# Transformer layer on eight cores: first operands loaded as f32 and cast on chip, and four local reorderings

## What was changed

- K's weights and chunk 0 of x (six pieces of 1 MB) are read as f32 by SyncE's queue into six buffers `first`, and cast to bf16 by VectorE (three) and ScalarE (three). GpSimd's queue begins with V's weights, once the third piece has landed; before, it held everything in this order.
- The scores of step 2 are put behind the first step's share of projections.
- V's weight sums of the second group move from step 14 to step 17 of slot 3.
- The six `wdx` pieces are loaded earlier, three of them released by the end of the product m1, not m6, and each beside every second `wd` piece; three of them have other places.
- For three of the last four tiles ScalarE normalises all four column blocks; before, VectorE had the fourth.

```diff
+FIRST = (("w", 0), ("x", 0, 0), ("x", 0, 1), ("w", 1), ("x", 1, 0), ("x", 1, 1))
@@ last_loads
-        order.insert(order.index(extra - PIECES + k) + 1, extra + k)
+        beside = extra - 2 * PIECES + 2 * k + 1 if k < 3 else extra - PIECES + 2 * (k - 3) + 1
+        order.insert(order.index(beside) + 1, extra + k)
@@ Mem
+        first_at = (*(r3 + 8192 * j for j in range(5)), r4 + 18432)
+        self.first = [at(o, f"first{j}", [128, HC // 2, 256], F32) for j, o in enumerate(first_at)]
...
-                    for j, o in enumerate((w0, w0 + 4096, w0 + 8192, w0 + 12288, r1 + 65536, r1 + 69632))]
+                    for j, o in enumerate((r1 + 65536, r1 + 69632, r1 + 73728, w0, w0 + 4096, w0 + 8192))]
...
+    def first_place(self, j):
+
+        if FIRST[j][0] == "w":
+            return self.wq[0][:, 8 * FIRST[j][1]:8 * FIRST[j][1] + 8, :]
+        return self.x[0][:, FIRST[j][1], FIRST[j][2]]
@@ pe_plain
-            t.wait_ge(S.first_in[2 * kh + th], FIRST_IN[2 * kh + th])
+            if th == 0:
+                t.wait_ge(S.first_cast_v, 2 * kh + 1)
+                t.wait_ge(S.first_cast_a, kh + 1)
+            elif kh == 0:
+                t.wait_ge(S.first_cast_v, 2)
+            else:
+                t.wait_ge(S.first_cast_a, 3)
@@ pe_program
-            if n + 2 < ahead:
+            if 0 < n < ahead - 2:
                 pe_scores(t, S, M, n + 2, exact)
             while bundles and spent < fill_target(n):
                 spent += next(fill)
+            if n == 0 and ahead > 2:
+                pe_scores(t, S, M, 2, exact)
@@ act_last_norm
-    for k in range(3):
+    for k in range(4 if tt < 3 else 3):
@@ act_program
+    for j in (1, 3, 5):
+        a.wait_ge(S.first_in[j], 16)
+        a.copy(out=M.first_place(j), in_=M.first[j][:]).then_inc(S.first_cast_a, 1)
@@ dve_weight_sums
     if kind == "K" and pair == 0:
-        for q in range(4):
-            v.wait_ge(S.first_in[q], FIRST_IN[q])
+        v.wait_ge(S.first_cast_v, 1)
+        v.wait_ge(S.first_cast_a, 2)
@@ dve_finish_last
+        if tt < 3:
+            continue
         v.wait_ge(S.l_sum, 4 * tt + 4)
         v.tensor_scalar(out=buf[:, 1536:2048], in0=buf[:, 1536:2048], scalar1=T[:, 11:12],
                         scalar2=rstd, op0=ALU.subtract, op1=ALU.mult).then_inc(S.l_done, 1)
@@ dve_program
+    for j in (0, 2, 4):
+        v.wait_ge(S.first_in[j], 16)
+        v.tensor_copy(out=M.first_place(j), in_=M.first[j][:]).then_inc(S.first_cast_v, 1)
...
-            if s == PAIR_SLOTS - 1 and i in (10, 14):
+            if s == PAIR_SLOTS - 1 and i in (10, 17):
@@ pool_first (removed; its calls went through GpSimd's queue)
-        g.dma_start(out=M.wq[0][:, rows, :], in_=M.d_wqkv[0, 0, :, rows, :]
-                    ).then_inc(S.first_in[2 * kh], 16)
-        for th in range(2):
-            g.dma_start(out=M.x[0][:, kh, th], in_=M.d_x[0, 0, kh, th]
-                        ).then_inc(S.first_in[2 * kh + th], 16)
@@ pool_program
-    pool_first(g, S, M)
+    g.wait_ge(S.first_in[2], 16)
@@ sp_wd_load
-        y.wait_ge(S.down_done, product_end(ch, "m6"))
+        y.wait_ge(S.down_done, product_end(ch, "m1" if piece < 3 else "m6"))
@@ sp_first (new)
+    src = (M.d_wqkv[0, 0, :, 8 * FIRST[j][1]:8 * FIRST[j][1] + 8, :] if FIRST[j][0] == "w"
+           else M.d_x[0, 0, FIRST[j][1], FIRST[j][2]])
+    y.dma_start(out=M.first[j][:], in_=src).then_inc(S.first_in[j], 16)
@@ sp_program
+    for j in range(len(FIRST)):
+        sp_first(y, S, M, j)
```

More of the change, by code:

```diff
@@ L62 @@
 TURNED_RING = 4
-FIRST_IN = (32, 16, 32, 16)
+FIRST = (("w", 0), ("x", 0, 0), ("x", 0, 1), ("w", 1), ("x", 1, 0), ("x", 1, 1))
 def slot_bundles(s):
@@ L319 @@
 ONE = """
-    consts plain_done plain_evac proj_done act_read dve_read x_sum w_sum w_part scores_done exp_done pv_done rcp_done ctx_evac deq_part deq_done
+    consts first_cast_v first_cast_a plain_done plain_evac proj_done act_read dve_read x_sum w_sum w_part scores_done exp_done pv_done rcp_done ctx_evac deq_part deq_done
     max_scores max_read max_step nm_done nrow_out nrow_in ok_part ok_done ok_sum flag_done
@@ L328 @@
 """.split()
-SEVERAL = {"ctx_stored": TURNED_RING, "pk_in": CODE_RING, "wt_stored": 2, "ctxt_in": CTXT_RING, "xr_in": OUT_RING, "h1_stored": OUT_RING, "h1t_stored": 2, "h1t_in": 1, "wraw_in": 2, "t_in": 1, "t_stored": 1, "wd_in": WD_RING, "out_last": 2, "wdx_in": 1}
+SEVERAL = {"ctx_stored": TURNED_RING, "pk_in": CODE_RING, "wt_stored": 2, "ctxt_in": CTXT_RING, "xr_in": OUT_RING, "h1_stored": OUT_RING, "h1t_stored": 2, "h1t_in": 1, "wraw_in": 2, "t_in": 1, "t_stored": 1, "wd_in": WD_RING, "out_last": 2, "first_in": len(FIRST), "wdx_in": 1}
 POOL_ONE = "bias_in wk_in wv_in wq_in".split()
-POOL_SEVERAL = {"x_in": 2, "first_in": 4, "wp_in": 4, "res_in": 3, "out_stored": 2}
+POOL_SEVERAL = {"x_in": 2, "wp_in": 4, "res_in": 3, "out_stored": 2}
 Sems = collections.namedtuple("Sems", [*ONE, *SEVERAL, *POOL_ONE, *POOL_SEVERAL])
@@ L1100, in act_program @@
     r = TILES - 1
-    a.wait_ge(S.l_norm, 12)
-    a.wait_ge(S.l_done, 4)
+    a.wait_ge(S.l_norm, 15)
+    a.wait_ge(S.l_done, 1)
     a.dma_start(out=M.d_out[r * 128:(r + 1) * 128, 1024:2048],
@@ L1724, in dve_program @@
 def dve_program(v, S, M, exact):
+    for j in (0, 2, 4):
+        v.wait_ge(S.first_in[j], 16)
+        v.tensor_copy(out=M.first_place(j), in_=M.first[j][:]).then_inc(S.first_cast_v, 1)
+    v.wait_ge(S.first_cast_a, 3)
+    v.wait_ge(S.first_cast_v, 3)
     for j in range(2):
@@ L1805, in dve_program @@
         beside = dve_down(v, S, M, ch, exact)
-def pool_first(g, S, M):
-    for kh in range(2):
-        rows = slice(8 * kh, 8 * kh + 8)
-        g.dma_start(out=M.wq[0][:, rows, :], in_=M.d_wqkv[0, 0, :, rows, :]
-                    ).then_inc(S.first_in[2 * kh], 16)
-        for th in range(2):
-            g.dma_start(out=M.x[0][:, kh, th], in_=M.d_x[0, 0, kh, th]
-                        ).then_inc(S.first_in[2 * kh + th], 16)
 def pool_x(g, S, M, gc):
@@ L2090, in sp_wd_load, with sp_first @@
     y.dma_start(out=M.wd[b][:, 0:units], in_=src).then_inc(S.wd_in[b], 16)
+def sp_first(y, S, M, j):
+    src = (M.d_wqkv[0, 0, :, 8 * FIRST[j][1]:8 * FIRST[j][1] + 8, :] if FIRST[j][0] == "w"
+           else M.d_x[0, 0, FIRST[j][1], FIRST[j][2]])
+    y.dma_start(out=M.first[j][:], in_=src).then_inc(S.first_in[j], 16)
 def sp_program(y, S, M, exact):
+    for j in range(len(FIRST)):
+        sp_first(y, S, M, j)
     if not exact:
@@ L2169, in sp_program @@
         cols = slice(0, 2048 if tt < 3 else 1024)
-        y.wait_ge(S.l_norm, 3 * tt + (3 if tt < 3 else 2))
-        if tt < 3:
-            y.wait_ge(S.l_done, tt + 1)
+        y.wait_ge(S.l_norm, 4 * tt + (4 if tt < 3 else 2))
         y.dma_start(out=M.d_out[r * 128:(r + 1) * 128, cols],
```

## What the kernel has to compute

```python
x = jnp.transpose(query, (1, 0, 2)).reshape(sq * b, h)      # 4 x 4096 tokens, h = 2048, f32
mixed = x @ Wqkv.T                                          # 16 heads of 128
...
attn = softmax(einsum('gqd,gkd->gqk', q, k) * norm)
ctx = einsum('gqk,gkd->gqd', attn, v)
x = layernorm(x + (ctx @ Wproj.T + bproj))
gate_up = einsum('bsh,oh->bso', x, dequant_fp4(gate_up_packed, scales))   # 2 x 5632 rows
hh = silu(gate) * up
y = einsum('bsi,hi->bsh', hh, dequant_fp4(down_packed, scales))
y = y / sqrt(mean(y * y) + 1e-6)
out = layernorm(x + y)
```

## Baseline

| | us |
|---|---|
| median of 3 executions | 3805.67 (3803.6 to 3808.15) |
| the profiled execution, its own time | 3806.78 |
| span of its slowest core (core 2), first to last instruction | 3805.2 |
| spans of the eight cores | 3795.7 to 3805.2 |
| TensorE matmul busy | 3750.8 (99%) |
| VectorE busy | 2421.0 (64%) |
| ScalarE busy | 1431.2 (38%) |
| share of TensorE in the chain that ended last | 93% |

### One profiled run, no edit

The page is one execution under the profiler, slowest core; times in us unless marked ns, Lnnn a source line. Parts: engine busy times, 40 slices in busy tenths (PEclk is TensorE's granted clock), DMA queues, the critical chain, the costliest instruction groups (busy, mean ns, idle before and its releaser), DMA issues.

```text
span 3805.2 us, 83145 instructions; the slowest of 8 cores (3795.7 to 3805.2 us)
## 1 busy us (share of the span) xinstructions
PE 3750.8 (99%) x31393; PEld 2432.2 (64%) x31393; DVE 2421.0 (64%) x4361; ACT 1431.2 (38%) x1735; POOL 221.8 (6%) x421
## 2 busy tenths in 40 slices
PE   7999999999999999999999999999999999999998
PEld 5888888887788888888754444444444444444443
DVE  3466666666776666767336778876604687666328
ACT  0255555556555555566862221211110111112000
POOL 1100000000000000000000000000001010000002
PEclk9999999999999999999999999999999999999999
DMA  8868677686776766767755567732357433222566
GB/s 137 134 126 149 135 138 152 125 160 125 160 149 133 148 130 138 157 143 154 143 126 178 187 217 261 258 119 104 107 166 232 149 133 128 84 88 94 158 208 211
DMA packets 380571, 574.86 MB, mean 151 GB/s; under 512 B 186000, under 2 KB 264848, under 8 KB 360592
## 3 DMA queue, kind: packets, MB, share of 16 engines
q1 hardware_dynamic: 330496, 364.45, 31.2%
q0 software_dynamic: 46080, 183.52, 28.1%
q10 hardware_dynamic: 3600, 21.50, 1.4%
HBM read 584.06 MB, written 138.41 MB: 190 GB/s over the span
## 4 chain that ended last, share of the span: by engine, by line
PE 93%; DMA 2%; DVE 2%; ACT 2%; issue 1%; POOL 0%; DVEq 0%; ACTq 0%; POOLq 0%; SPq 0%
PE pJ L641 14%; PE pS L789 14%; PE pC L734 11%; PE pS L715 10%; PE pJ L651 10%; PE pC L789 8%; PE pS L877 6%; PE pJ L789 6%; PE pJ L757 6%; PE pC L877 3%; PE pJ L877 3%; ACT P L982 2%; DMA x<-xc 1%; DMA wd<-wdt_scr 1%; PE pS L782 0%
## 5 line engine op out<-in xcount | busy, mean ns | idle before, releaser
L982 ACT ACTIVATE P<-pS 128x1024 bf16<-128x1024 f32 x1024 | 1036.2, 1026 | 487.0 <-PE pS L715 479.5
L734 PE MATMUL pC<-V,P 128*128 128x129 bf16 x8192 | 633.1, 220 | 3.4 <-DVE ctxg L1261 3.1
L715 PE MATMUL pS<-Q,K 128*128 128x512 bf16 x2048 | 609.4, 379 | 2.8 <-ACT P L982 2.3
L734 PEld LDWEIGHTS pC<-V,P 128*128 128x128 bf16 x8192 | 534.0, 98 | 35.0 <-issue 6.5
L641 PE MATMUL pJ<-x,wq 128*128 128x256 bf16 x2256 | 327.8, 274 | 4.2 <-DMA x<-xc 2.8
L641 PEld LDWEIGHTS pJ<-x,wq 128*128 128x128 bf16 x2256 | 213.2, 98 | 79.4 <-issue 6.4
L1828 POOL DMA_DIRECT2D x<-xc x260 | 138.5, 535 | 1655.9 <-PE pJ L651 1597.3
L1042 ACT ACTIVATE slo<-tu 128x512 bf16<-128x512 f32 x88 | 55.4, 630 | 477.5 <-DVE tu L1452 477.5
L651 PEld LDWEIGHTS pJ<-wq,x 128*128 128x128 bf16 x3024 | 196.4, 98 | 45.6
L641 PE MATMUL pJ<-xs,ws 128*128 128x256 bf16 x1504 | 222.0, 273 | 2.3 <-DVE V L1180 1.4
L651 PE MATMUL pJ<-wq,x 128*128 128x128 bf16 x3024 | 224.0, 219 | 0.0
(11 more groups left out here) (213 smaller groups left out, 5512.3 us busy)
## 6 DMA issues: line engine op xcount, KB each, us to landing
x<-xc POOLq DMA_DIRECT2D x264, 512.0 KB, 7.3
wraw<-wraw_scr SPq DMA_DIRECT2D x88, 1024.0 KB, 4.8
wraw_scr<-bits SPq DMA_DIRECT2D x88, 512.0 KB, 5.0
wd<-wdt_scr SPq DMA_DIRECT2D x75, 512.0 KB, 5.1
wd<-wdn_scr SPq DMA_DIRECT2D x60, 512.0 KB, 4.4
wdn_scr<-bits SPq DMA_DIRECT2D x44, 512.0 KB, 5.4
wt<-wdn_scr SPq DMA_DIRECT2D x44, 512.0 KB, 7.0
wdt_scr<-wt SPq DMA_DIRECT2D x44, 512.0 KB, 9.2
```

Of the source, the lines that this page charges most:

```text
L715: mm = t.matmul(M.pS[n % 2][:, h * 512:(h + 1) * 512], M.K[s % 2][:, l, kt * 128:(kt + 1) * 128], M.Q[s % 2][:, l, qc * 512:(qc + 1) * 512 ...
L734: mm = t.matmul(M.pC[:, o:o + 129], M.P[n % 3][:, h * 512 + qt * 128:h * 512 + (qt + 1) * 128], M.V[s % 2][:, 2 * p + h, l, :], start=(p = ...
L982: a.activation(out=M.P[n % 3][:], in_=M.pS[n % 2][:], func=AF.Exp, bias=0.0, scale=NORM).then_inc(S.exp_done, 1)
```

## Measured

New time over old: 1.0036, so close to no change.

The kernel did not become faster: it took 1.0036 times the kernel before, 95% interval 1.0018 to 1.0053, where 0.998 was forecast. The changed kernel has one such execution, the profiled one: 3812.3 us beside 3806.8 us.

A forecast was written before the change was run, and what follows sets the result against it. TensorE is busy 99% of the span, so only its idle stretches can be saved: 2.0 + 2.7 + 2.3 + 1.4 = 8.4 us gives 3797.3 us; with a little coming back as other waits, 3797.7 us, range 3793 to 3803.

The forecast's parts named there:

- chunk 1 arrives 2.0 us sooner: At the start: chunk 1 of x arrives 2.0 us sooner, and the gain stays, as TensorE hardly waits afterwards.
- The forecast had named the danger: At the start: six f32 pieces sharing engines with V's and Q's weights put K's last cast 12 us later, ending about 3809 us.
- TensorE's own 28 us of plain projections: At the start: with K's last pieces sharing the engines, TensorE's 28 us of plain projections come close to bounding it.
- The scores of the third step of attention (step 2) put behind the first step's projections: In attention: the scores' wait of 0.83 us for the exponential goes, since TensorE has other work there.
- V's weight sums moved three steps later: In attention: the context product's wait of 1.92 us, while VectorE made V's weight sums ahead of its evacuation, goes.
- Weight pieces loaded earlier for the last tiles: Before the last tiles: TensorE's wait of 2.3 us for weight pieces queued behind the extra ones goes once they are spread out.
- The fourth block of three last tiles normalised by ScalarE: In the last tiles: VectorE sets the pace; without its fourth block each of three tiles starts 0.47 us earlier, 1.4 us.
- The store behind the last tile: At the very end, after the last normalisation: the prediction gave it no term and no change in time.

## Looking back

### Why the forecast failed

The forecast was 8 us faster; the kernel before took 3804 to 3808 us and the changed one 3812 us. The main cause is the new start, in which K's weights and chunk 0 come as f32 by SyncE's queue and are cast on VectorE and ScalarE. It lost 2.0 us where 2.0 us of gain were forecast (the first scores of attention came at 162.8 us on the mean core, 160.8 before). Its three casts on ScalarE, together with ScalarE's taking over the fourth column block of three of the last tiles, also moved ScalarE's instruction stream so that the issue of the very last store took over 3 us, which moved the end by another 2.0 us. With the new start alone the mean core took 3802.0 us over seven executions, 3800.0 before over 13; the whole kernel took 1.0015 of the time before (interval 0.9998 to 1.0031). With the old start put back and the four other steps kept, it took 0.9979 of the time before (0.9968 to 0.9991), 3799.3 us beside 3803.9 on the mean core. So the four other steps bring 4 to 5 us, and the start with the store takes some 4 us back. That makes the mean core level with the kernel before or little above it (+1.4 us in the profiled execution). The rest of the 5.5 us between the two profiled executions is the spread of the slowest core, told at the end of this section.

**The step that chunk 1 arrives 2.0 us sooner (right) and that this stays (wrong).** All 14 MB that are read up to chunk 1 had landed by 48 to 49 us on every core; before, VectorE could start on chunk 1 only at 50.1 us on the mean core. But its arrival had ceased to count: TensorE no longer waited for chunk 1 at all. The forecast had named the danger, that K's last pieces share the DMA engines with V's weights, and put TensorE's own 28 us of plain projections close to the bound. They were the bound. Once the third of the six pieces had landed, GpSimd's queue sent V's and Q's weights and chunk 1 beside the other three. The last piece, which before was used without a wait in a run of products that began at 23.5 us, was cast only by 33 us:

```profile
31.10 1.90 ACT L1089 CAST x<-first 128x2048 bf16<-128x2048 f32 x1 [11.57 <-DMA first<-xc]
```

TensorE waited 7.1 us for it on that core, and V's products behind it began at 37.3 us on the mean core, not 31.5. From there TensorE had no more wait for a transfer, so that of the 5.8 us all but 2.0 were won back by the first scores. An order in one queue is a priority, and the split had given it up. This fits the section "Issuing engines are not separate DMA queues" of the Trainium skill's page "DMA: Bandwidth & Descriptors", which says that transfers started by different engines run on the same 16 DMA engines and interleave.

With V's weights held back until the fifth piece had landed, V began 4.7 us sooner (32.6 us, not 37.3), which shows the sharing; but the first scores stayed at 162.8 us, and the wait moved to V's weights and chunk 1. On four of the eight cores the DMA engines stood half idle or more at the handover from one queue to the other, and there the first scores came 2.7 us later than before; on the three cores without such a gap they came 0.7 us later. That kernel's mean core was nevertheless 3799.5 us over seven executions, about level with the kernel before, as its attention was 3 us shorter than the changed kernel's.

Some of the loss went on VectorE. Before, it finished Q's weights 1.97 us ahead of chunk 1; after, the operation on them and two sums of 1.22 us stood behind TensorE's last plain product, and TensorE waited 2.6 us for them (0.9 before on the core shown).

**The scores of the third step of attention (step 2) put behind the first step's projections, forecast 0.83 us (hardly gained).** The wait vanished and came back as 0.41 + 0.76 us for VectorE's evacuations (its copies out of PSUM), since the products that now ran first needed their banks free. From the first scores to the first context product the mean core took 4.2 us before, 4.5 after, and 4.0 with the old start put back.

**V's weight sums moved three steps later, forecast 1.92 us (right, over-sized).** The wait is 0.54 us on every core, a gain of 1.4 us. The context product still needs the evacuation, and VectorE's reciprocal and product come just before it; a wait that is moved off isn't worth its whole length.

**Weight pieces loaded earlier for the last tiles, forecast 2.3 us (right in kind, over-sized).** The waits fell from 2.3 to 0.4 us, each on the slowest core of its own run. But five of eight cores had none before; the mean was 0.6 us and fell to 0.1.

**The fourth block of three last tiles normalised by ScalarE, forecast 1.4 us (right).** From the end of TensorE to the last normalisation the mean core took 9.05 us before and 7.45 after: 1.6 us. VectorE's row for the last tile of the changed kernel, which now waits for TensorE, shows that little more was to be had:

```profile
3795.11 0.70 DVE L1668 BATCH_NORM_STATS2 statY<-pJ 128x6 f32<-128x512 f32 x1 [0.25 <-PE pJ L911]
```

**The store behind the last tile, taken as unchanged (wrong).** The forecast ended its sum at the last normalisation. From there to the end it took 8.2 us, not 6.2, and ScalarE's issue of the store 3.1 to 3.7 us on all eight cores, not 0.37. With the same store issued by SyncE it was 6.04 us to the end, with the old start put back 6.05, with the new start alone 6.1, and with 15 wait instructions more in ScalarE's stream 6.4, the issue at 0.37 us in the last three. So the slow issue belongs to the position in ScalarE's instruction stream; neither the casts alone nor the last-tile step alone brings it.

What happens at that position isn't shown. A fetch of ScalarE's next instructions fits all these runs. During the slow issue the trace has packets of an instruction queue (core 5, 3791 to 3793 us; packets, MB, share), but the kernel before has them too at the same distance behind the last normalisation, after an issue of 0.37 us (core 5, 3792 to 3794 us, second line), so they don't decide it:

```profile
q14 instruction: 4, 0.03, 12.6%
```

```profile
q14 instruction: 3, 0.02, 3.8%
```

The Trainium skill's page "Runtime: NRT & Kernel Launch", section "Instruction fetch mechanics", says that an engine's instructions come by its own DMA queue in blocks of 256 instructions and that the cost of crossing a block is mostly hidden. If the 3 us here are such a crossing, they stood in the open, with nothing left to hide them behind.

**The slowest core.** The metric is the slowest of eight, and what made core 0 slowest isn't in any of these terms. It waited 8.2 us because `pb`, the partial sum that VectorE copies out of a PSUM bank, wasn't done, most of it when VectorE was itself waiting 7.70 us for a store of dequantised weights to land:

```profile
997.61 0.29 DVE L1214 TENSOR_SCALAR bits<-pk 128x256 int32<-128x256 int32 x1 [7.70 <-DMA wraw_scr<-bits]
...
998.85 1.87 PE L657 MATMUL pJ<-xs,wq 128*128 128x256 bf16 x8 [5.17 <-DVE pb L1192]
```

Such a wait costs more than its length, as the granted clock shows in the 10 us behind it, on core 0 and then on core 7, which had no such wait (us, busy time and count by engine, then granted clock, DMA share, GB/s):

```profile
1000.00:1010.00 10.00, 10.00 (x104) 8.23 (x103) 7.88 (x17) 3.91 (x5) 1.06 (x2) 0.84 0.66 110
1000.00:1010.00 10.00, 10.00 (x110) 8.21 (x108) 8.37 (x24) 4.88 (x7) 0.00 (x0) 1.00 0.51 153
```

TensorE was busy throughout on both, but at a clock of 0.84 on core 0 and 1.00 on core 7. From the first to the last scores core 0 took 1799.6 us and core 7 1785.6: 14.0 us, of which the waits are 8.2. A clock of 0.97 over the 200 us from 900 to 1100 us, beside 1.00 on core 7, makes some 6 us more (an estimate: 0.03 of 200 us). That is nearly all of the 15.3 us between the spans of these two cores.

The sum of these waits differs from core to core: 0.4 to 4.0 us before, 0 to 8.2 after, 0.7 to 2.6 with the new start alone, 0 to 4.1 with V's weights behind the fifth piece. The means are 2.3, 2.9, 1.8 and 1.7 us. They don't follow the change. Why two cores drew 8 us in the profiled execution stays open. Attention took 1787.3 to 1789.1 us on the mean core in the five other profiled executions with the same two steps there, and 1790.4 in this one; so part of even the mean core's +1.4 us may be chance.

### What to carry over

When a stage is bound by transfers, moving some of them to a second queue takes away their order, and a piece that is needed early can then come later even though the whole comes sooner; so ask which piece the consumer needs next and what will now run beside it. Where a wait is removed, look one resource further, for the PSUM bank, the copy out of it or the weight operation that comes last after it, and count only the difference. In a kernel whose end is a single short chain, read the issue time of the last store after every change of that engine's program, and compare the mean of the cores by stage before the slowest core.

### What was not expected of the hardware

- The issue of one store by ScalarE took 3.1 to 3.7 us on all eight cores in one arrangement of its instructions and 0.37 us in three others (the start put back, the start alone, 15 more waits). It was there again, 3.0 to 3.5 us, in the kernel that differed only in GpSimd's wait.
- When GpSimd's queue started as the fifth of SyncE's six pieces landed, the 16 DMA engines fell to 0.2 to 0.4 busy for two slices of 1.5 us on four of the eight cores; when it started as the third landed, no core shows such a gap.
- After a wait of 5.17 us TensorE's granted clock was 0.84 from 1000 to 1010 us, with TensorE busy throughout; a core without such a wait had 1.00.
- Two chips gave the kernel before different times: medians of 3806.1 and 3810.8 us. The ratios compare kernels measured together on one chip; the changed kernel's own stage times come from another session than those of the experiments, so differences of 1 us between them prove little.
